# Sixteen equal sections over a ring of one section, with GpSimd counting landed blocks

### What does this kernel compute?

```python
keep = (u >= 0.1).astype(x.dtype)
x_drop = x * keep / (1.0 - 0.1)
x = _layernorm(x + jnp.matmul(adj, x_drop), axis=-1)   # eps = 1e-5, no scale or shift
```

### What does the change do?

All 64 row blocks now go through one loop of 16 sections of 4 row blocks (2 x 256 columns). The ring holds exactly one section, 64 blocks of 2 KB per partition, so that every block has a fixed place; 14 sections come in loads of 24, 20 and 20 blocks, the last two in finer loads. GpSimd waits for each load and adds its number of blocks to one semaphore, `blocks_landed`; TensorE waits on that count in 19 steps per section, of 4 blocks and, at the end of the section, of 2 and 1, and counts `steps_used` for the refill. The matmul that puts the centred `x` into `z` moves from the section's end to its middle. The wide section and the two single row blocks are gone, with the fold of their halves; the last store now holds four row blocks.

```diff
-HALF = 3 * P
-CB = 2 * HALF // P
-TB = 16
-SLOTS = 3
-LOOPED = 9
-WIDE = 4 * P
-WIDE_LOADS = [12, 12, 12, 8, 8, 4, 4, 4]
-SINGLE_LOADS = [[24, 24, 16], [18, 14, 10, 8, 6, 4, 2, 2]]
...
+HALF = 256
+WIDTH = 2 * HALF
+CB = WIDTH // P
+SECTIONS = 16
+STEPS = [4] * 14 + [2, 2, 2, 1, 1]
+LOADS = [24, 20, 20]
+LAST_LOADS = [[24, 20, 12, 8], [20, 12, 10, 8, 6, 2, 2, 2, 1, 1]]
+LOOPED = SECTIONS - len(LAST_LOADS)
...
+def starts(sizes):
+    return [sum(sizes[:k]) for k in range(len(sizes))]
+def steps_to(block):
+    return next(k for k in range(len(STEPS) + 1) if sum(STEPS[:k]) >= block)
...
-        adj_ring = sb("adj_ring", [P, SLOTS * SLOT])
+        adj_ring = sb("adj_ring", [P, ROWS * WIDTH])
...
+            for k, first in enumerate(starts(LOADS)):
+                piece = slice(first * WIDTH, (first + LOADS[k]) * WIDTH)
+                sp.dma_start(adj_ring[:, piece], load_of(adj_sections[0], LOADS, k, WIDTH)).then_inc(adj_loaded[k], 16)
+            with sp.Fori(1, LOOPED) as g:
+                for k, first in enumerate(starts(LOADS)):
+
+                    sp.wait_ge(steps_used, (g - 1) * len(STEPS) + steps_to(first + LOADS[k]))
+                    piece = slice(first * WIDTH, (first + LOADS[k]) * WIDTH)
+                    sp.dma_start(adj_ring[:, piece],
+                                 load_of(adj_sections[g], LOADS, k, WIDTH)).then_inc(adj_loaded[k], 16)
+            for i, loads in enumerate(LAST_LOADS):
+                for k, first in enumerate(starts(loads)):
+                    sp.wait_ge(steps_used, (LOOPED + i - 1) * len(STEPS) + steps_to(first + loads[k]))
+                    piece = slice(first * WIDTH, (first + loads[k]) * WIDTH)
+                    sp.dma_start(adj_ring[:, piece], load_of(adj_last[i], loads, k, WIDTH)).then_inc(last_loaded[i][k], 16)
...
+            with pool.Fori(0, LOOPED) as g:
+                for k in range(len(LOADS)):
+                    pool.wait_ge(adj_loaded[k], (g + 1) * 16)
+                    pool.sem_inc(blocks_landed, LOADS[k])
+            for i, loads in enumerate(LAST_LOADS):
+                for k, blocks in enumerate(loads):
+                    pool.wait_ge(last_loaded[i][k], 16)
+                    pool.sem_inc(blocks_landed, blocks)
...
+            with pe.Fori(0, SECTIONS) as g:
+                for first, blocks in zip(starts(STEPS), STEPS):
+                    if first == ROWS // 2:
+
+                        pe.wait_ge(z_begin, g + 1)
+                        nc.tensor.matmul(z[:, 0:CB * D], ident[:, :], xc_flat[:, bass.ds(g * (CB * D), CB * D)],
+                                         start=True, stop=False)
+                    pe.wait_ge(blocks_landed, g * ROWS + (first + blocks))
+                    for b in range(first, first + blocks):
+
+                        for h in range(2):
+                            at = b * WIDTH + h * HALF
+                            last = nc.tensor.matmul(acc[h * D:(h + 1) * D, 0:HALF], xd[:, b, :],
+                                                    adj_ring[:, at:at + HALF],
+                                                    start=(b == 0), stop=(b == ROWS - 1))
+                    last.then_inc(steps_used, 1)
+                pe.wait_ge(acc_copied, g + 1)
+
+                for k in range(2):
+                    last = nc.tensor.matmul(z[:, k * P:(k + 1) * P], aggT[:, k * P:(k + 1) * P], ident[:, :],
+                                            start=False, stop=(k == 1))
+                last.then_inc(z_ready, 1)
...
-            with act.Fori(0, LOOPED) as g:
-                act_section(act, g, (g + 1) * TILES, HALF)
...
+            with act.Fori(0, SECTIONS - 1) as g:
+                act_section(act, g)
+
+            act.wait_ge(z_begin, SECTIONS)
+            act.dma_start(out_rows[:, 0:(SECTIONS - 1) * CB * D],
+                          xc_flat[:, 0:(SECTIONS - 1) * CB * D]).then_inc(out_stored, 16)
+            act_section(act, SECTIONS - 1)
+            act.wait_ge(z_begin, SECTIONS + 1)
+            act.dma_start(out_rows[:, (SECTIONS - 1) * CB * D:ROWS * D],
+                          xc_flat[:, (SECTIONS - 1) * CB * D:ROWS * D]).then_inc(last_stored, 16)
```

More of the change, by code:

```diff
@@ L10, with build @@
 BANK = 512
-HALF = 3 * P
-CB = 2 * HALF // P
-TB = 16
-TILES = ROWS // TB
-SLOT = TB * 2 * HALF
-SLOTS = 3
-LOOPED = 9
-TOGETHER = 3
-MAIN = LOOPED * TILES
-WIDE = 4 * P
-WIDE_CB = 2 * WIDE // P
-WIDE_ROW0 = LOOPED * CB
-WIDE_LOADS = [12, 12, 12, 8, 8, 4, 4, 4]
-SINGLE_ROW = [WIDE_ROW0 + WIDE_CB, WIDE_ROW0 + WIDE_CB + 1]
-SINGLE_LOADS = [[24, 24, 16], [18, 14, 10, 8, 6, 4, 2, 2]]
-DIRECT = [0, 1]
-LOADS = [MAIN + len(WIDE_LOADS), MAIN + len(WIDE_LOADS) + len(SINGLE_LOADS[0])]
+HALF = 256
[6 more added lines that the diff above has]
+LOOPED = SECTIONS - len(LAST_LOADS)
 P_DROP = 0.1
 EPS = 1e-5
[L39 to L59, removed]
+def starts(sizes):
+    return [sum(sizes[:k]) for k in range(len(sizes))]
+def steps_to(block):
+    return next(k for k in range(len(STEPS) + 1) if sum(STEPS[:k]) >= block)
+def build(nc, x, adj_sections, adj_last, u, out):
     f32 = mybir.dt.float32
@@ L84, in build @@
         ident = sb("ident", [P, P])
-        fold = sb("fold", [P, D])
         eps = sb("eps", [P, 1])
@@ L88, in build @@
         xd_sum = sb("xd_sum", [P, ROWS])
[L89 to L99, removed]
+        aggT = sb("aggT", [P, HALF])
+        sq = sb("sq", [P, CB, D])
+        sq_sum = sb("sq_sum", [P, CB])
+        std = sb("std", [P, CB])
+        rstd = sb("rstd", [P, CB])
         acc = bank("acc")
         z = bank("z")
-        acc1 = [bank(f"acc1_{i}") for i in range(2)]
-        z1 = [bank(f"z1_{i}") for i in range(2)]
         u_loaded = sem("u_loaded")
         x_loaded = sem("x_loaded")
-        adj_loaded = [sem(f"adj_loaded{i}") for i in range(SLOTS)]
-        last_loaded = [sem(f"last_loaded{i}") for i in range(len(LAST))]
-        tile_used = sem("tile_used")
+        adj_loaded = [sem(f"adj_loaded{i}") for i in range(len(LOADS))]
+        last_loaded = [[sem(f"last_loaded{i}_{k}") for k in range(len(loads))] for i, loads in enumerate(LAST_LOADS)]
+        blocks_landed = sem("blocks_landed")
+        steps_used = sem("steps_used")
         mask_ready = sem("mask_ready")
@@ L117, in build @@
         ident_ready = sem("ident_ready")
-        fold_ready = sem("fold_ready")
         acc_copied = sem("acc_copied")
@@ L125, in build, with load_of @@
         z_begin = sem("z_begin")
[L126 to L131, removed]
         out_stored = sem("out_stored")
-        wide_stored = sem("wide_stored")
         last_stored = sem("last_stored")
+        def load_of(section, sizes, k, width):
+            first = P * sum(sizes[:k]) * width
+            return section[first:first + P * sizes[k] * width].rearrange("(p c) -> p c", p=P)
         block = ctx.enter_context(nc.Block())
@@ L165, in _ @@
                                     base=0, pattern=[[-1, P]], channel_multiplier=1).then_inc(ident_ready, 1)
[L167 to L203, removed]
@@ L205, in fold_back @@
-        def fold_back(pe, i):
-            pe.wait_ge(acc1_copied, i + 1)
-            return nc.tensor.matmul(z1[i][:, 0:D], aggT1[i][:, :], fold[:, :], start=False, stop=True)
+            with pool.Fori(0, LOOPED) as g:
[6 more added lines that the diff above has]
+                    pool.sem_inc(blocks_landed, blocks)
@@ L212, in _ @@
             pe.wait_ge(ident_ready, 1)
-            pe.wait_ge(fold_ready, 1)
             pe.wait_ge(xd_ready, 1)
[L215 to L244, removed]
-                        if i == 0:
-                            turn_back(pe, LOOPED, WIDE)
-                        else:
-                            fold_back(pe, 0).then_inc(z1_ready, 1)
@@ L250, in _ @@
-            pe.wait_ge(last_loaded[n], 16)
-            multiply_direct(pe, 1, LAST[n][0], SINGLE_LOADS[1][-1], first)
-            fold_back(pe, 1).then_inc(z1_ready, 1)
-        def act_section(act, section, loads, width):
-            cb = 2 * width // P
-            act.wait_ge(tile_used, loads)
-            nc.scalar.copy(aggT[:, 0:width], acc[:, 0:width]).then_inc(acc_copied, 1)
-            act.wait_ge(z_ready, section + 1)
-            nc.scalar.activation(sq[:, 0:cb].rearrange("p b d -> p (b d)"), z[:, 0:cb * D],
+            with pe.Fori(0, SECTIONS) as g:
[17 more added lines that the diff above has]
+                last.then_inc(z_ready, 1)
@@ L261, in act_section @@
+        def act_section(act, g):
+            act.wait_ge(steps_used, g * len(STEPS) + len(STEPS))
+            nc.scalar.copy(aggT[:, :], acc[:, 0:HALF]).then_inc(acc_copied, 1)
+            act.wait_ge(z_ready, g + 1)
+            nc.scalar.activation(sq[:, :, :].rearrange("p b d -> p (b d)"), z[:, 0:CB * D],
                                  ACT.Square).then_inc(squares_ready, 1)
-            act.wait_ge(sq_summed, section + 1)
-            nc.scalar.activation(std[:, 0:cb], sq_sum[:, 0:cb], ACT.Sqrt,
+            act.wait_ge(sq_summed, g + 1)
```

(93 more changed lines are left out.)

### What did one profiled run look like?

How to read it: one execution, slowest core, us unless ns; L and a number is a source line. 1 busy time by engine, 2 the same in 40 slices (tenths; PEclk the granted TensorE clock), 3 DMA queues, 4 the chain that set the end, 5 groups by cost and what they waited for, 6 DMA issues and landing times.

```text
span 646.2 us, 6234 instructions
## 1 busy us (share of the span) xinstructions
PE 508.4 (79%) x2906; PEld 217.7 (34%) x2906; DVE 38.8 (6%) x42; ACT 37.7 (6%) x56; POOL 0.7 (0%) x6
## 2 busy tenths in 40 slices
PE   0286888787879787877978797778798879867997
PEld 0132333233334332333433343233333323222356
DVE  3920000000000000000000000000000000000000
ACT  0000020002002000200200020010002000100001
POOL 0000000000000000000000000000000000000000
PEclk9998988979989897989889798998898979888999
DMA  9999999999999999999999999999999999999995
GB/s 375 426 430 438 436 438 436 438 433 426 427 423 430 435 438 438 438 435 429 429 429 423 438 435 438 438 435 432 426 432 423 435 435 438 441 427 419 422 422 228
DMA packets 8794, 274.89 MB, mean 425 GB/s; under 512 B 1232, under 2 KB 1488, under 8 KB 2256
## 3 DMA queue, kind: packets, MB, share of 16 engines
q1 hardware_dynamic: 8208, 272.63, 98.0%
q10 hardware_dynamic: 576, 2.10, 0.8%
HBM read 272.63 MB, written 2.10 MB: 425 GB/s over the span
## 4 chain that ended last, share of the span: by engine, by line
DMA 67%; PE 32%; SPq 0%; issue 0%; ACT 0%; DVE 0%
DMA adj_ring<-adj_tiles 56%; PE acc L172 30%; DMA adj_ring<-adj_last 11%; PE acc L194 1%; PE z L180 1%; PE z L186 0%; SPq L148 0%; PE z L202 0%; SPq L141 0%; SPq L143 0%; SPq L140 0%; SPq L155 0%; ACT sq L270 0%; ACT std L273 0%; DVE y L313 0%
## 5 line engine op out<-in xcount | busy, mean ns | idle before, releaser
L172 PE MATMUL acc<-adj_ring,xd 128*64 128x384 f32 (+1 forms) x2560 | 476.5, 535 | 132.9 <-DMA adj_ring<-adj_tiles 121.2
L172 PEld LDWEIGHTS acc<-adj_ring,xd 128*64 128x64 f32 x2560 | 191.8, 147 | 411.4 <-issue 256.0
L299 DVE TENSOR_REDUCE sq_sum<-sq 128x6 f32<-128x384 f32 (+1 forms) x10 | 5.7, 566 | 570.3 <-ACT sq L260 570.3
L258 ACT COPY aggT<-acc 128x384 f32<-128x384 f32 (+1 forms) x10 | 4.9, 489 | 579.0 <-PE acc L172 579.0
L194 PE MATMUL acc<-adj_ring,xd 128*64 128x128 f32 x252 | 15.1, 276 | 1.7 <-DMA adj_ring<-adj_last 1.7
L194 PEld LDWEIGHTS acc<-adj_ring,xd 128*64 128x64 f32 x252 | 13.7, 137 | 3.4 <-DMA adj_ring<-adj_last 2.6
L258 ACT ACT_TABLE_LOAD x9 | 11.5, 1283 | 1.2 <-DVE eps L317 1.1
L263 ACT ACT_TABLE_LOAD x9 | 11.5, 1283 | 0.2
L180 PE MATMUL z<-xc,ident 128*128 (+1 forms) x20 | 9.3, 549 | 0.0
L186 PEld LDWEIGHTS z<-ident,aggT 128*128 128x128 f32 x62 | 7.7, 191 | 3.3 <-ACT aggT L258 3.2
L186 PE MATMUL z<-ident,aggT 128*128 128x128 f32 x62 | 8.7, 277 | 0.0
(11 more groups left out here) (20 smaller groups left out, 7.8 us busy)
## 6 DMA issues: line engine op xcount, KB each, us to landing
adj_ring<-adj_tiles SPq DMA_DIRECT2D x36, 6144.0 KB, 32.7
adj_ring<-adj_last SPq DMA_DIRECT2D x3, 6144.0 KB, 33.3
adj_ring<-adj_last SPq DMA_DIRECT2D x2, 4096.0 KB, 26.6
adj_ring<-adj_last SPq DMA_DIRECT2D x3, 2048.0 KB, 27.3
adj_ring<-adj_last SPq DMA_DIRECT2D x2, 1536.0 KB, 26.7
xd<-u SPq DMA_DIRECT2D x1, 2048.0 KB, 7.8
xc<-x SPq DMA_DIRECT2D x1, 2048.0 KB, 12.2
out<-xc ACTq DMA_DIRECT2D x1, 1728.0 KB, 23.2
```

Of the source, the lines that this page charges most:

```text
L172: last = nc.tensor.matmul(acc[h * D:(h + 1) * D, 0:width], xd[:, first + b, :], adj_ring[:, col:col + width], start=(first + b == 0), stop ...
L258: nc.scalar.copy(aggT[:, 0:width], acc[:, 0:width]).then_inc(acc_copied, 1)
L299: nc.vector.tensor_reduce(sq_sum[:, 0:cb], sq[:, 0:cb], AX.X, ALU.add).then_inc(sq_summed, 1)
```

### How fast was the old version?

| | before |
|---|---|
| median of 3 runs | 647.49 us (647.46 to 647.57) |
| the profiled execution | 647.95 us, span 646.2 us |
| TensorE matmul busy | 508.4 us (79%) |
| VectorE, ScalarE, GpSimd busy | 38.8, 37.7, 0.7 us |
| moved by DMA | 274.89 MB, mean 425 GB/s |
| chain that ended last | DMA 67%, TensorE 32% |
| granted TensorE clock, mean | 0.928 of full |

### What was predicted before the run?

The prediction took the adjacency stream to bound the bulk and the ending to decide the change: +2.0 backlog, +0.9 tail, +0.2 store, −0.5 piece sizes, about +2.6 us, so 650.0 us, range 646.8 to 652.8.

### Faster or slower?

Change in run time: +0.31%.

The changed kernel takes 649.55 us (median of 9 runs, 649.44 to 649.86), the kernel before 647.61 us beside it. The ratio is 1.0031 with a 95% interval of 1.0022 to 1.0039: slower, by 1.9 us or 0.3%. The profiled execution took 649.66 us with a span of 647.9 us, 1.7 us more than before.

The account below looks back on a forecast made before the run.

Parts of the forecast that it names:

- The stream stays as it was: Bulk, 300 to 580 us: same 268 MB of adjacency, about as many loads, no starving, rate still 433 GB/s.
- The hope against the forecast: Whole stream: uniform loads lift 433 to 438 GB/s, giving 6 us, ending near 644 us; chance of faster 0.13.
- GpSimd's hop costs tenths: Between load and TensorE: GpSimd's counting adds some tenths of a us per load, paid only at the end.
- TensorE ends some 2 us behind the last landing: Last section: late loads arrive faster than TensorE works off its backlog; +2.0 us.
- The price of a block: TensorE's matmuls: one block at 256 columns takes about 0.44 us, against 0.605 us to load it.
- The slow restart: Last section: 64 blocks take at least 28 us, more after idling; twelve blocks took 12.09 us where 10.6 is full speed.
- The longer tail: After the last matmuls: copy, turn and chain handle four row blocks; 0.9 us more than before.
- the larger store: Last store at the kernel's end: being larger, it adds 0.2 us.
- Better piece sizes at the end: Last loads of the stream: somewhat better piece sizes give back 0.5 us.

### Why was the prediction right?

The forecast was 650.0 us, slower by 2.6 us; measured were 649.55 us and 1.9 us slower. The cause is the ending. The last section now holds four row blocks where two sections of a single one stood, and that costs twice: TensorE is still 2.2 us from done when the last load has landed, and the tail behind it is 1.4 us longer. Against this the last load lands 1.7 us earlier. The runs show the cause from both sides. With the old ring, loop and waits kept, and only the ending replaced by sections of six and four row blocks, the kernel took 650.17 us against 647.6. With all of the change kept, but finer loads in the last section, steps on the ends of the loads and only one of the last four row blocks normalised and stored at the end (the other three are left out of the normalisation and stored before), it took 647.58 us against 647.55.

- **The stream stays as it was: right.** From 300 to 580 us the rate is 433 GB/s before and 432 after. The hope against the forecast, that uniform loads would lift it to 438 GB/s and end near 644 us, did not come true.
- **GpSimd's hop costs tenths: it is less.** The forecast had no row for this price and left it out of the sum. In the chain of waits it is 0.09 us from the landing at 631.48 us to the matmul at 631.57. With TensorE waiting on the loads itself the kernel took 649.45 us.
- **TensorE ends some 2 us behind the last landing: right, 2.2 us, but in part by luck.** The last load has landed at 640.26 us, and the matmuls end at 642.42. The price of a block was well put: 64 records in 7.15 us are 0.447 us per block, where 0.44 had been read off wider matmuls (eight blocks of the summed dimension, which the forecast calls row blocks). The Trainium skill (TensorE: Matmul & The Clock Gate, section "Wait — 56ns, not 53.3ns?") gives the columns over 2.4 GHz plus about 2.5 ns for back-to-back matmuls, which by its figures is an estimate of 109 ns for 256 columns; the trace has 112 ns per record, within 3 ns of it.
- **Part of this backlog was not foreseen, and part of what was foreseen is not in it.** The steps of four do not end where the loads end, so that two landed blocks stood idle through a wait of 1.2 us. With the steps cut on the loads alone the kernel took 648.64 us, 0.9 us less, and TensorE ended 1.3 us behind the last landing; without this flaw the forecast's 2 us would have been too much. With finer loads besides, it ended 0.8 us behind, and the kernel took 648.30 us. The slow restart that the forecast counted did come: the last section begins after 4.86 us of idling, and its first 50 records take 7.59 us, where 5.6 us (50 times 112 ns) is full speed. The granted clock was half of full (the 1.2 GHz level) from 608.77 to 612.60 us. But TensorE then waited twice more for loads, 1.16 us until 626.68 and 1.21 us until 631.57 us, so the restart is not on the path to the end. The backlog comes from the size of the late loads: when the load of 8 blocks has landed, at 631.48 us, 24 blocks are left to multiply and only 14 to load.
- **The longer tail costs 0.9 us, the larger store 0.2: right, slightly low.** Measured were 1.06 and 0.3 us. Normalising and storing one row block instead of four took 0.72 us off the measured time, and 0.99 us off the tail in the trace. On stores, the Trainium skill (DMA: Bandwidth & Descriptors, section "Anatomy of one DMA — SWDGE (gpsimd) path") states some 2.0 us fixed plus the bytes at 436 GB/s, for transfers issued by GpSimd; as an estimate that is 2.1 us for 32 KB and 2.3 us for 128 KB. From the issue to the landing the traces show 1.5 and 1.8 us, issued by ScalarE: about half a microsecond less than the estimate, and 0.3 us apart where the estimate has 0.2. To the end of the span it is 2.0 and 2.3 us.
- **Better piece sizes at the end give back 0.5 us: the term that was mis-sized.** The last load landed at 640.26 us instead of 641.94, so 1.7 us came back. This is why less than 2.6 us was measured; each of the other terms came out 0.1 to 0.2 us above the forecast. Piece sizes are not shown to be the reason. A load raises its semaphore in sixteen parts. Those of the last load land on average at 639.38 us before and at 638.69 after, which is 0.7 us; the other 1.0 us lies in the last part, 2.6 us behind this average before and 1.6 after. In the kernel before one part is late alone: fifteen have landed by 640.20 us, the last at 641.94. Up to the load that landed at 627.22 us the last part was 0.2 to 0.4 us behind the fifteenth, from the next load on at least 1.7 us. In between, from 629.26 us on, the kernel before read 16 KB of instructions by DMA, which took 1.1 us; it has four such reads after 560 us, and the changed kernel has none after 62 us. No run tested whether these reads make the part late. With TensorE's last two sections outside the loop, and TensorE waiting on the loads itself, four such reads came back, and the last part was only 0.3 us behind the fifteenth. The cause stays open.

### What carries over to other kernels?

In a kernel that its stream bounds, a change of tiling is priced at the end: ask how far the consumer is behind when the last load lands, and how much work one output needs after that. Here a block takes 0.447 us to multiply and about 0.63 us to load at the end (14 blocks in 8.8 us), so a late load must be small against what follows it: behind a load of 8 blocks only 14 were to come, and TensorE ended 2.2 us late. An earlier start of the last section did not help where a later load was waited for. Every landed piece must be usable at once: steps that a counter gates should end where the loads end. Fine late loads keep the backlog short, and a narrow last section keeps the tail short.

### What was not expected of the hardware?

A count kept by GpSimd as a middleman between the loads and TensorE is nearly free: 0.09 us from a landing to the matmul in the chain of waits, and no difference in the kernel's time beyond the spread of the runs (649.55 us with it, 649.45 without). And the end of a stream is not sharp: a load counts as landed with the last of its sixteen parts, and for the last load this part came 2.6 us behind the average of the sixteen in the kernel before and 1.6 us in the changed one.
